# A transformer kernel with its retention layers run as two interleaved token halves, and weight rounding moved from GpSimd to ScalarE and VectorE

**Trace summary.** How to read it: one execution, slowest core, us unless ns; L and a number is a source line. 1 busy time by engine, 2 the same in 40 slices (tenths; PEclk the granted TensorE clock), 3 DMA queues, 4 the chain that set the end, 5 groups by cost and what they waited for, 6 DMA issues and landing times.

```text
span 832.2 us, 10197 instructions
## 1 busy us (share of the span) xinstructions
PE 651.9 (78%) x3652; PEld 522.3 (63%) x3665; DVE 528.7 (64%) x1081; ACT 248.4 (30%) x414; POOL 175.0 (21%) x142
## 2 busy tenths in 40 slices
PE   3778879984899999993649964997795289678985
PEld 3566767563788888882437653775574267456763
DVE  5632636427677867768674476656567954767884
ACT  1422424512332322320222222323332043135432
POOL 7400600064000000008391007006300400270000
PEclk9765979985799999998678566999797789879997
DMA  7272752020013434342020001001200100010001
GB/s 215 65 154 92 188 89 78 3 77 0 3 52 128 123 87 132 101 152 63 1 76 26 2 1 55 9 1 52 76 2 1 51 1 1 4 46 1 1 1 51
DMA packets 44821, 46.99 MB, mean 56 GB/s; under 512 B 6612, under 2 KB 35940, under 8 KB 44648
## 3 DMA queue, kind: packets, MB, share of 16 engines
q1 hardware_dynamic: 44152, 44.80, 19.0%
q0 software_dynamic: 624, 1.61, 0.8%
HBM read 40.94 MB, written 5.32 MB: 56 GB/s over the span
## 4 chain that ended last, share of the span: by engine, by line
PE 21%; DVE 20%; issue 5%; ACT 5%; POOL 1%; ACTq 0%; DVEq 0%; POOLq 0%
PE PS L1254 4%; PE PS L1256 4%; PE PS L1255 4%; PE PS L1632 3%; PE PS L1645 2%; DVE XN L806 2%; DVE nv L825 2%; DVE stats L793 1%; PE PS L1302 1%; DVE QKL L1141 1%; DVE nv L824 1%; DVE WT L1211 1%; PE PS L1260 1%; DVE QKH L1140 1%; ACT QKH L765 1%
## 5 line engine op out<-in xcount | busy, mean ns | idle before, releaser
L1254 PE MATMUL PS<-HH,WFH 128*128 128x512 f32 x244 | 97.4, 399 | 0.0
L1255 PE MATMUL PS<-HL,WFH 128*128 128x512 f32 x244 | 96.2, 394 | 0.0
L1256 PE MATMUL PS<-HH,WFL 128*128 128x512 f32 x244 | 96.0, 394 | 0.0
L413 POOL TENSOR_TENSOR WFH<-RAW,zeros 128x512 fp32r<-128x512 f32 (+2 forms) x22 | 28.6, 1300 | 173.4 <-PE PS L1256 111.0
L1302 PE MATMUL PS<-ident,XN 128*128 128x128 f32 x112 | 22.8, 371 | 49.8 <-DVE XN L806 49.7
L413 POOL TENSOR_TENSOR WAH<-RAW,zeros 128x512 fp32r<-128x512 f32 (+1 forms) x12 | 10.8, 900 | 239.8 <-DMA RAW<-in_L_attn_Wq 177.7
L1254 PE MATMUL PS<-QKH,WFH 128*128 128x512 f32 x96 | 41.7, 434 | 22.1 <-DVE QKL L1141 15.6
L1256 PEld LDWEIGHTS PS<-HH,WFL 128*128 128x128 f32 x244 | 46.6, 191 | 10.0
L1254 PEld LDWEIGHTS PS<-HH,WFH 128*128 128x128 f32 x244 | 46.6, 191 | 9.7
L1255 PEld LDWEIGHTS PS<-HL,WFH 128*128 128x128 f32 x244 | 46.7, 191 | 9.5
L1302 PEld LDWEIGHTS PS<-ident,XN 128*128 128x128 f32 x112 | 19.0, 196 | 53.2 <-issue 38.8
(11 more groups left out here) (254 smaller groups left out, 1696.6 us busy)
## 6 DMA issues: line engine op xcount, KB each, us to landing
RES<-cw_scr SPq DMA_DIRECT2D x32, 256.0 KB, 3.2
RAW<-in_L_ffn_we SPq DMA_DIRECT2D x48, 128.0 KB, 2.2
RAW<-in_L_attn_W SPq DMA_DIRECT2D x16, 256.0 KB, 2.7
QS<-q_scr SPq DMA_DIRECT2D x16, 128.0 KB, 2.8
KS<-k_scr SPq DMA_DIRECT2D x16, 128.0 KB, 3.5
RAW<-in_L_ffn_ws SPq DMA_DIRECT2D x12, 128.0 KB, 5.5
DT<-in_L_wmod POOLq DMA_DIRECT2D x1, 1536.0 KB, 9.6
DT<-in_decay SPq DMA_DIRECT2D x1, 1536.0 KB, 8.0
```

Source lines behind the costliest of these rows:

```text
L413: g.link(pool.tensor_tensor(hi, raw, zeros[:].to_broadcast(raw.shape) if len(raw.shape) == 2 else zeros[:].unsqueeze(2).to_broadcast(raw.s ...
L1254: pe.matmul(dst, wh, xh, start=start, stop=False, skip_group_check=True)
L1255: pe.matmul(dst, wh, xl, start=False, stop=False, skip_group_check=True)
L1256: return pe.matmul(dst, wl, xh, start=False, stop=stop, skip_group_check=True)
```

**Timings so far.**

| | us |
|---|---|
| median of 3 runs | 835.92 (835.42 to 838.0) |
| the profiled execution, its time | 833.96 |
| its span | 832.2 |
| TensorE (PE) busy, matmuls | 651.9 (78%) |
| VectorE (DVE) busy | 528.7 (64%) |
| ScalarE (ACT) busy | 248.4 (30%) |
| GpSimd (POOL) busy | 175.0 (21%) |

**Reference program.**

```python
def layer_norm(x, g, b):
    mu = jnp.mean(x, axis=-1, keepdims=True)
    var = jnp.var(x, axis=-1, keepdims=True)
    return (x - mu) * jax.lax.rsqrt(var + EPS) * g + b

def msr(x, Wq, Wk, Wv, Wg, Wo, gg, gb, D):
    ...
    scores = jnp.einsum('bnhd,bmhd->bhnm', q, k) * D
    y = jnp.einsum('bhnm,bmhd->bnhd', scores, v).reshape(b, s, H)
    y = group_norm(y, gg, gb)
    return jax.nn.silu(x @ Wg) * y @ Wo

for i in range(L):                       # L = 2
    xn = layer_norm(x, ln_gamma, ln_beta)
    ret = msr(xn, Wq[i], Wk[i], Wv[i], Wg[i], Wo[i], gn_gamma[i], gn_beta[i], D) + x
    rn = layer_norm(ret, ln_gamma, ln_beta)
    ffn = jax.nn.gelu(rn @ W1[i] + b1[i]) @ W2[i] + b2[i]
    x = ffn + ret
```

**Change tried.** GpSimd no longer splits weights from the last round of experts on. ScalarE rounds each weight piece, VectorE centres Wv and forms the rests. ScalarE computes each gelu of the feed-forward part twice, once into the rounded tile and once in full, and rounds the gated retention output. VectorE keeps the rests. Variance roots of the layer norms go to GpSimd as a power of -0.5; the group norm keeps its Newton steps on VectorE, fewer of them. The modulation of the first layer's input moves from GpSimd to VectorE. Each half has its own PSUM banks, buffers and semaphores, and each engine has a written-out list in which steps of the two halves alternate, from the last round of experts to the end of the kernel. Matmuls on rounded parts stand as steps apart from those on rests. The mathematics is the same; the diff is cut to its core.

```diff
-                    if n < 4:
-                        split(WAH[:, n], WAL[:, n], raw2[n % 2])
...
+            def inverse_root(h):
+
+                seen[h] += 1
+                pool.wait_ge(dve_mv[h], seen[h])
+                g.link(pool.tensor_scalar(pw[:, h], mvh[:, h, :, 1], EPS, None, ALU.add))
+                pool.tensor_tensor(rs[:, h], pw[:, h], pw[:, 2], ALU.pow).then_inc(pool_rs[h], 1)
...
+            def round_weights(i, n):
+                act.wait_ge(ld_raw[n % 2], 480 + 112 * i + 16 * (n // 2 + 1))
+                if n == 2:
...
+                raw, whi, _ = piece_of(i, n)
+                act.copy(whi, raw).then_inc(act_wl, 1)
...
+            def gelu_hi(i, h, j):
+                act.wait_ge(f_up[h], 8 * i + j + 1)
+                if j >= 4:
+                    act.wait_ge(f_dn[h], 8 * i + j - 3)
+                act.activation(QK1H[h][:, j % 4, :], PS[:, 4 * h + j % 2, :], ACT.Gelu_apprx_tanh, bias=b1[:, i, j:j + 1]).then_inc(f_hh[h], 1)
+
+            def gelu(i, h, j):
+                if j >= 3:
+                    act.wait_ge(f_hu[h], 8 * i + j - 2)
+                act.activation(GL[:, h, j % 3, :], PS[:, 4 * h + j % 2, :], ACT.Gelu_apprx_tanh, bias=b1[:, i, j:j + 1]).then_inc(f_act[h], 1)
...
+            def gate_hi(i, h):
+                act.wait_ge(dve_y[h], 3 * i + 2)
+                act.copy(HH[:, :, h * HALF:(h + 1) * HALF], HFh[h][:]).then_inc(act_y[h], 1)
...
+            def statistics(src, h):
+
+                for j in range(TH):
+                    d.mark(dve.bn_stats(stats[:, j, :], src[:, TH * h + j, :]))
+                d.settle()
+                for j in range(TH):
+                    ins = dve.bn_aggr(mvh[:, h, j, :], stats[:, j, :])
+                    if j < TH - 1:
+                        d.mark(ins)
+                ins.then_inc(dve_mv[h], 1)
+                taken[h] += 1
+
+            def scaling(src, h):
+
+                dve.wait_ge(pool_rs[h], taken[h])
+                for j in range(TH):
+                    t = TH * h + j
+                    ins = dve.tensor_scalar(XN[:, t, :], src[:, t, :], mvh[:, h, j, 0:1], rs[:, h, j:j + 1], ALU.subtract, ALU.mult)
+                    if j < TH - 1:
+                        d.mark(ins)
+                ins.then_inc(xn[h], 1)
+
...
+            def rest_weights(i, n):
+                dve.wait_ge(act_wl, 14 * i + n + 1)
+                raw, whi, wlo = piece_of(i, n)
+                dve.tensor_tensor(wlo, raw, whi.bitcast(F32), ALU.subtract).then_inc(prep, 1)
...
-                    d.link(dve.tensor_copy(QKH[:, s % 4, :], SIL[:, s % 2, :]))
-                    dve.tensor_tensor(QKL[:, s % 4, :], SIL[:, s % 2, :], QKH[:, s % 4, :].bitcast(F32), ALU.subtract).then_inc(dve_hu, 1)
...
+            def hidden1(i, h, j):
+                dve.wait_ge(f_act[h], 8 * i + j + 1)
+                if j >= 4:
+                    dve.wait_ge(f_dn[h], 8 * i + j - 3)
+                dve.tensor_tensor(QK1L[h][:, j % 4, :], GL[:, h, j % 3, :], QK1H[h][:, j % 4, :].bitcast(F32), ALU.subtract).then_inc(f_hu[h], 1)
...
+            group_norm(0, 0)
+            decayed(0, 1, 8, 9)
+            mean_squares(0, 1, 0)
+            decayed(0, 1, 9, 10)
+            mean_squares(0, 1, 1)
+            decayed(0, 1, 10, 12)
+            gate(0, 0)
+            decayed(0, 1, 12, 14)
+            gate_lo(0, 0)
+            decayed(0, 1, 14, 16)
+            mean_squares(0, 1, 2)
+            residual(0, 0, 0)
+            statistics(RES, 0)
+            mean_squares(0, 1, 3)
+            group_norm(0, 1)
+            scaling(RES, 0)
+            gate(0, 1)
+            gate_lo(0, 1)
+            normed_lo(0, 2)
+            residual(0, 1, 0)
+            rest_weights(1, 4)
+            statistics(RES, 1)
...
-                for s in range(16):
-                    if s == 4:
-                        turn_in(1, XN, l0 + 4)
-                    if 1 <= s < 15:
-                        ffn_up(s + 1)
-                    pe.wait_ge(dve_hu, u0 + s + 1)
-                    if s == 0:
-                        pe.wait_ge(dve_r, 4 * i + 2)
-                    down(W2H[:, s % 8, :], W2L[:, s % 8, :], s, s // 8, s % 8 == 0, s % 8 == 7)
-                    if s == 11:
-                        turn_out(0, 6, 4 + 2 * i + 1)
-                turn_in(0, XN, l0 + 5)
...
+            def ffn_down_hi(i, h, j):
+                pe.wait_ge(prep, NU + 14 * i + 11 + j // 2)
+                pe.wait_ge(f_hh[h], 8 * i + j + 1)
+                for m in range(KC):
+                    ms = slice(m * P, (m + 1) * P)
+                    mm_hi(PS[:, 4 * h + 2 + m, :], W2H[:, j, ms], W2L[:, j, ms], QK1H[h][:, j % 4, :], j == 0)
+
+            def ffn_down_lo(i, h, j):
+                pe.wait_ge(f_hu[h], 8 * i + j + 1)
+                for m in range(KC):
+                    ins = mm_lo(PS[:, 4 * h + 2 + m, :], W2H[:, j, m * P:(m + 1) * P], QK1L[h][:, j % 4, :], j == 7)
+                ins.then_inc(f_dn[h], 1)
...
+            ffn_down_hi(0, 0, 4)
+            ffn_down_lo(0, 0, 4)
+            ffn_down_hi(0, 0, 5)
+            ffn_down_hi(0, 1, 0)
+            ffn_down_lo(0, 0, 5)
+            ffn_down_lo(0, 1, 0)
+            ffn_down_hi(0, 0, 6)
+            ffn_up(0, 1, 2)
+            ffn_down_lo(0, 0, 6)
+            ffn_down_hi(0, 1, 1)
+            ffn_down_hi(0, 0, 7)
+            ffn_down_lo(0, 1, 1)
```

More of the change, by code:

```diff
@@ L332, in mixture @@
                         load_expert(k, u - 2)
+                    if last and k in (3, 4):
+                        load_piece(0, k - 3)
             with sp.Fori(1, NU // 4 - 1) as i:
@@ L495, in _ @@
[L495 to L511, removed]
+            seen = [0, 0]
@@ L750, in gates @@
+            u0 = 2 * NU
             def gates(s):
@@ L783, in _ @@
-            for h in range(2):
-                gated_out(1, GB, pe_dn, u0 + 12 + 4 * h, 4 + 2 * NL, h)
+            act.wait_ge(ld_vec, 16 * (2 + 4 * NL))
+            unit_hi(NU // 4 - 1, 2)
+            silu(0)
+            hidden_hi(0)
+            unit_hi(NU // 4 - 1, 3)
+            silu(1)
+            silu(2)
+            round_weights(0, 0)
+            hidden_hi(1)
+            round_weights(0, 1)
+            hidden_hi(2)
+            silu(3)
+            hidden_hi(3)
+            silu(4)
@@ new lines, in _ @@
+            projected_hi(0, 1, 1)
+            squared(0, 0, 0)
+            round_weights(1, 1)
+            gates1(0, 1)
+            retained(0, 0, 1)
+            values1(0, 1)
+            round_weights(1, 2)
+            squared(0, 0, 1)
+            round_weights(1, 3)
+            retained(0, 0, 2)
+            squared(0, 0, 2)
+            retained(0, 1, 0)
+            retained(0, 0, 3)
+            squared(0, 0, 3)
+            squared(0, 1, 0)
+            retained(0, 1, 1)
+            squared(0, 1, 1)
@@ new lines, in _ @@
+            group_affine(0, 0)
+            gate_hi(0, 0)
+            retained(0, 1, 2)
+            squared(0, 1, 2)
+            retained(0, 1, 3)
+            squared(0, 1, 3)
+            group_affine(0, 1)
+            normed_hi(0, 2, 2)
+            gate_hi(0, 1)
+            normed_full(0, 2, 2)
+            round_weights(1, 4)
+            round_weights(1, 5)
+            gelu_hi(0, 0, 0)
+            gelu(0, 0, 0)
+            gelu_hi(0, 0, 1)
+            gelu(0, 0, 1)
+            gelu_hi(0, 0, 2)
@@ new lines, in _ @@
+            gelu(0, 0, 2)
+            gelu_hi(0, 0, 3)
+            gelu(0, 0, 3)
+            gelu_hi(0, 0, 4)
+            gelu(0, 0, 4)
+            gelu_hi(0, 0, 5)
+            gelu(0, 0, 5)
+            normed_hi(1, 2, 6)
+            normed_full(1, 2, 6)
+            gelu_hi(0, 0, 6)
+            gelu(0, 0, 6)
+            gelu_hi(0, 0, 7)
+            gelu(0, 0, 7)
+            gelu_hi(0, 1, 0)
+            round_weights(1, 6)
+            gelu(0, 1, 0)
+            gelu_hi(0, 1, 1)
+            gelu(0, 1, 1)
@@ new lines, in _ @@
+            gelu_hi(0, 1, 2)
+            gelu(0, 1, 2)
+            ffn_out(0, 0)
+            gelu_hi(0, 1, 3)
+            round_weights(1, 7)
+            gelu(0, 1, 3)
+            gelu_hi(0, 1, 4)
+            gelu(0, 1, 4)
+            gelu_hi(0, 1, 5)
+            round_weights(1, 8)
+            gelu(0, 1, 5)
+            gelu_hi(0, 1, 6)
+            gelu(0, 1, 6)
+            gelu_hi(0, 1, 7)
+            round_weights(1, 9)
+            normed_hi(0, 3, 0)
+            gelu(0, 1, 7)
@@ new lines, in _ @@
+            round_mlp(0)
+            gates1(1, 1)
+            retained(1, 0, 1)
+            values1(1, 1)
+            round_mlp(1)
+            squared(1, 0, 1)
+            retained(1, 0, 2)
+            squared(1, 0, 2)
+            retained(1, 1, 0)
+            retained(1, 0, 3)
+            squared(1, 0, 3)
+            squared(1, 1, 0)
+            retained(1, 1, 1)
+            squared(1, 1, 1)
+            group_affine(1, 0)
+            gate_hi(1, 0)
+            retained(1, 1, 2)
@@ new lines, in _ @@
+            squared(1, 1, 2)
```

(262 more changed lines are left out.)

1307 lines of the change are left out of this document (812 added, 495 removed).

**Forecast.** A chain across engines, with no engine full, was taken as the bound. Waits 50 us, other idle time 12, clock and undisturbed VectorE 12 make 74 us, so 836 becomes 762 us, between 732 and 797.

**Effect.** Change in run time: -12.4%.

The kernel went from 835.73 us to 732.65 us (730.39 to 735.97), a ratio of 0.8765 with a 95% interval of 0.8727 to 0.8802. The profiled execution took 730.39 us.

A forecast was written before the change was run, and what follows sets the result against it.

The forecast's parts named there:

- The bound: In the last 472 us a chain across engines bounds, no engine is full; TensorE, busy 346 us, becomes the bound.
- The three waits: TensorE's waits for VectorE: normalised tokens 39.1 us, gelu rests 15.6, last expert products 13.2; of 67.9 us, 50 go.
- Other idle time: Of TensorE's other 58 us of idle time in the last 472 us, a fifth goes, or 12 us.
- Clock and undisturbed VectorE: Higher granted clock as TensorE pauses less, faster VectorE steps without GpSimd's splits beside it: together 12 us on the path.
- VectorE's load: In the last 472 us, VectorE falls from 314 to some 294 us: casts and small root steps go, weight rests come.
- The small root steps: VectorE's small steps of the roots go, one group of 30 costing 12.0 us; with sister steps estimated at 35 us.
- ScalarE at 185 us: ScalarE, busy 137 of the last 472 us, gains 22 us of gelus and some 25 us of rounding, reaching 185.
- The rival: Fixed written-out orders let one late step hold up both halves; interleaving fills only 15 us, time 846 us; slower given 0.03.
- The weight rests: VectorE gains 28 pieces and six of double size, about 30 us, ahead of steps that TensorE waits for.

**Why the prediction was right, and where it was too small.**

Direction and range were right, though the range held only just, and with some luck: 762 us was forecast, 732 to 797 us as the range, and 732.65 us was measured, 0.65 us inside its edge; one of the four executions, 730.39 us, lies outside. The change gave 103 us where 74 were expected.

The main cause is the interleaving of the two token halves, and the second, nearly as large, is that GpSimd no longer splits weights beside VectorE. Their sizes are known only within bounds. With the halves interleaved, but the weight splits and the roots of the layer norms left to the engines that had them before, the kernel took 772.35 us, a ratio of 0.9305 to the kernel before, so 7.0% of the 12.35%. From the output transposes of the experts' half 0 to the end, the stretch in which the change acts, that is 51.7 of 89.6 us; ScalarE's doubled gelu and a shorter Newton chain are in it. Taking splits and roots off as well gave the other 37.9 us, and in the otherwise unchanged kernel before, thinning the splits alone gave 43.8 us of that stretch and a ratio of 0.9545.

From the other side, with everything of the change kept and only the lists put back to one half after the other, the kernel took 806.59 us, a ratio of 0.9691: 77 us more by the ratios, 68.1 us in that stretch. This is an upper bound of what interleaving the two retention layers is worth, and the 38.7 us that they gained in the kernel told above, of its 51.7, are the figure from the other side. For the kernel in sequence has three PSUM banks for the scores of a half where the kernel before had six, and its two retention layers took 328 us, no less than the 324.8 us of before and far more than the 290.1 us of the kernel before with thinned splits, which runs in sequence too.

Point by point:

- **The bound.** It was said that a chain across engines bounds the retention part, that no engine is full, and that TensorE would become the bound. That held. TensorE's own work is 68% of the chain that ended last, where it was 21%, and in the stretch it is busy for 316.6 of 366.2 us.
- **The three waits, 67.9 us, of which 50 were to go.** The wait for normalised tokens, for gelu rests and for the last expert products fell to 2.6 us, so 65 went, with 2.4 us of waiting for the rounded gelu in their place. This term was too small by 13 to 15 us. It counted only a second stream that fills waits. But the largest, the wait for normalised tokens, was inflated by GpSimd: with the splits thinned in the otherwise unchanged kernel before, it fell from 39.1 to 14.7 us, and that kernel gained some 38 us.
- **Other idle time, 12 us.** From the experts' last part to the end TensorE's idle time fell by 76.3 us, and 65 of them are the three waits. That leaves 11, close to the forecast; it is a net figure, as some waits grew, that for the group norm from 7.6 to 11.5 us.
- **Clock and undisturbed VectorE, together 12 us.** The clock alone, as busy time of TensorE in that stretch, came out at 13.3 us. The part of the undisturbed VectorE was put far too low: thinning the splits alone shortened the stretch by 43.8 us in the kernel before, only 7.8 of them as busy time of TensorE. It shows in the waits above, so the sum came nearer than its terms. The clock's part depends on the order: against the sequential order, interleaving saved 24.1 us of TensorE's busy time in the two layers, at a granted clock of 0.86 to 0.89 instead of 0.77 to 0.79. Those are means over time at 2.4 GHz and at 1.2 GHz, the two levels. The Trainium skill, page "TensorE: Matmul & The Clock Gate", section "Part 1: The HAM clock gate", names the same two levels as what a gate passes when the engine has been busy or idle; by it, fewer pauses should bring a higher mean clock, and the traces agree.
- **VectorE's load, 314 us in the last 472, falling to 294.** From the experts' last part to the end it fell from 305.6 to 247.2 us, by 58 instead of 20, partly because the first pieces' rests are made ahead of that stretch. The small root steps were put at 35 us; those of 128x4 took 43.0 us in all, from 395 to 730 us. What was missed is that GpSimd's work had lengthened the steps that stayed. In the kernel before with thinned splits VectorE's 632 instructions of that stretch took 262.6 instead of 305.6 us; from 395 to 730 us, the scaling steps of the layer norm averaged 621 ns before and take 408 ns after.
- **ScalarE at 185 us.** It was 177.7 us from the experts' last part to the end, and it never became the bound. Making each gelu once again cost 10 us of the stretch, so doubling work on an engine with room was sound.
- **The rival: fixed lists where a late step stops both halves.** It didn't come about. The weight rests, 30 us forecast, took 28.7 us, and no wait of TensorE is put down to one. The 846 us given for this case don't follow from its terms: 836 less 15 and plus 30 is 851.
- **Ahead of the change's stretch** the profiled execution was 14.0 us quicker, which the forecast had not at all. About 3 us are a matter of where the cut lies. The rest is open, as kernels with the same instructions up to there reached that point between 362.4 and 373.1 us. So of the 29 us by which the forecast was too small, about half is the waits and about half lies where the forecast had no term.

What stays open: how much of the 68 to 77 us is the handicap of the sequential kernel rather than its order. Its three score banks cost some 14 us in waits and an unknown part in clock. By how much the two causes add up to more than their sum (16 to 19 us, if that kernel is taken as the second cause alone) is open for the same reason. Putting only the feed-forward part back in sequence, where the banks play no part, cost about 30 us by the ratios, between 16 and 43.

**What to carry to other kernels.**

When a chain across engines bounds a stretch and no engine is full, a second independent half in the in-order lists can be worth as much as shortening the chain, here 39 to 68 us in the two layers against 38 to 44 us in the whole stretch for the end of GpSimd's splits, and part of the gain comes as TensorE clock. Before pricing the waits, look in the timeline for steps of VectorE that take several times their usual duration while GpSimd works: such a wait is inflated, and interleaving does not hide it. Large elementwise work went well on the engine with room that doesn't disturb the bottleneck's feeder, here ScalarE, even where it is done twice.

**What the runs showed of the hardware.**

- VectorE's steps can be drawn out to the length of a GpSimd instruction. With five GpSimd additions of 1177 ns behind each root, scaling steps of 128x256 took 1131 ns instead of 408. In the kernel before, steps of 128x4 took 0.16 us alone and up to 2.8 us beside GpSimd (one ran from 653.16 to 655.98 us, beside a GpSimd subtraction of 653.10 to 655.96 us), and four scaling steps 3.95 instead of 1.38 us. The Trainium skill, page "SBUF — State Buffer", section "Who interferes with whom", says that a VectorE instruction in a 2-port mode and one of GpSimd shut each other out for a whole instruction, and that one with two SBUF inputs contends with a GpSimd instruction that reads SBUF; the lengths above agree. Not every such step is hit: the last of each Newton step (128x4, two SBUF inputs) took 162 ns in the mean of 30 in the kernel before, where the step ahead of it averaged 399. With the halves interleaved and the splits on GpSimd a step of the same form averaged 519.
- The statistics of the layer norm (BATCH_NORM_STATS2, one SBUF input) were not touched: their mean was 412 ns before and 413 ns after, and four of them took 1.40 us at 418.55 us of the trace of before, while GpSimd split weights without a pause. The same section of the Trainium skill says that an instruction with at most one SBUF input outside those modes doesn't contend; the trace agrees.
- A power of -0.5 on 128x4 took 1087 ns on GpSimd, with 434 ns for the addition ahead of it. Nine small steps of VectorE do the same at 0.16 us each when undisturbed, plus the gaps between them.
- Kernels with the same instructions up to the last part of the experts differed by up to 10.7 us there in their profiled executions.
